# Attention block of a two-layer kernel: maxima written as float32 into the turned rows, attended sums taken out of PSUM by VectorE, a float32 output projection

## The chip, the cores and the metric

The kernel runs on one core of one Trainium2 chip. The metric is the device time of one execution in microseconds (us). Engines are named as in the profile: PE is TensorE (PEld its weight loads), DVE is VectorE, ACT is ScalarE, POOL is GpSimd, SP is SyncE, which issues most DMAs.

## What is computed

A residual stream of 1024 tokens (4 sequences of 256) by 256 channels goes through four blocks, each behind a layer norm: a Mamba-style scan, a mixture of experts, an attention block and a second, sparse mixture of experts. The change touches the attention block alone:

```python
Q = (X @ Wq.T + bq).reshape(B, S, H, d_head) * scale     # B, S = 4, 256; H = 16 heads of 16
K = (X @ Wk.T + bk).reshape(B, S, H, d_head) * scale
V = (X @ Wv.T + bv).reshape(B, S, H, d_head)
scores = jnp.einsum('bqhd,bkhd->bhqk', Q, K)
scores = jnp.where(causal[None, None], scores, -jnp.inf)
attn = jax.nn.softmax(scores.astype(jnp.float32), axis=-1).astype(X.dtype)
out = jnp.einsum('bhqk,bkhd->bqhd', attn, V).reshape(B, S, D)
return out @ Wo.T + bo
```

## The kernel before

`run_stages` runs the four blocks one after another. Each block consists of parts (`with nc.Block()`), at whose end all engines meet at a barrier. Within a part each engine has its own list of instructions, run in the order of the code, and engines wait for one another by semaphores only. Attention has three parts: the projections to Q, K and V (`attention_projections`), the loop over heads, and the output projection with the residual and the next layer norm (both in `attention_heads`).

**The loop over heads** has 32 units: one unit is one sequence with a pair of heads. To keep float32 accuracy with float16 products, Q and K are stacks of high and low float16 parts. One row of each stack (`PEAK_ROW`) is free: in K it holds the constant 64, and in Q it takes minus the row's maximum over 64, so that the product already has the maximum taken off. For unit n the work goes round all engines:

- PE, `scores(n)`: four products and two mask products into banks 0 to 3 (L2177, L2159).
- DVE, `peak(n)`: two maxima over the keys, negated (L2283), then a scaling of the 4 results by 1/64 into a column of the zeroed float16 tile `peak_rows` (L2289).
- PE, `turn_peaks(n)`: two products against a float16 identity turn that tile into rows in bank 7 (L2187).
- DVE, `augment(n)`: adds the rows to Q (L2296).
- PE, `turned_scores(n)`: the scores with keys on the partitions, into banks 4 and 5 (L2201, L2159).
- ACT: four exponentials, to float32 and float16 (L2266, L2269). POOL: the low float16 part of the probabilities, 128x768 (L2243), and in 8 of the units the output bias onto one tile of the residual (L2246).
- PE, `attend(n)`: 12 small products with V, whose last column of ones gives the sums (L2219, L2220), into bank 6, which a set of two units shares.
- ACT, `copy_outputs(s)` for each set: bank 6 to SBUF (L2256). DVE, `normalize(s)`: reciprocal of the sums (L2304), high plus low part (L2305), product of the two (L2310).

PE's order in turn n is turn_peaks(n), turned_scores(n-1), scores(n+2), attend(n-3). DVE's is peak(n+1), augment(n) and, in even n from 6 on, normalize. `attend` of a set's first unit waits until the copy has emptied bank 6.

**The output projection** turns the attended tile by 16 float32 transposes (L2333), splits it into high and low float16 (ACT L2350, DVE L2358) and makes six float16 products for each of 8 tiles (`three_products`, L179 to L181). DVE then adds to the residual (L2363) and makes the statistics of the next norm (L108, L112, L127).

Of the kernel before, what the change touches and what calls it, by code (L numbers as in the profile page):

```python
# [18 lines left out]
P = 128  # L19
# [1875 lines left out]
def attention(nc, G, loads):  # L1895
# [8 lines left out]
    with ExitStack() as stack:  # L1904
# [5 lines left out]
            "w_o_hi": kit.sb("w_o_hi", [P, KT, DIM], F16),  # L1910
            "w_o_lo": kit.sb("w_o_lo", [P, KT, DIM], F16),
            "masks": kit.sb("attention_masks", [P, 3, P], BF16),
            "ident16": kit.sb("attention_identity16", [P, P], F16),
# [7 lines left out]
def attention_projections(nc, G, kit, A, loads):  # L1921
    x, bank, ident = G["x"], G["bank"], G["ident"]
    v, w_o_hi, w_o_lo, masks = A["v"], A["w_o_hi"], A["w_o_lo"], A["masks"]
    select = kit.sb("attention_selections", [P, 4, 4, P], F16)
    raw, biases, stack_bias, bv = loads.raw, loads.biases, loads.stack_bias, loads.bv
    consts, w_o, s_w, s_small = loads.consts, loads.w_o, loads.s_w, loads.s_small
# [14 lines left out]
    s_wo = kit.sem("w_o_split")  # L1941
# [38 lines left out]
    with nc.Block() as block:  # L1980
        @block.gpsimd
        def _(pool):
# [18 lines left out]
            pool.wait_ge(s_const, 6)  # L2001
            pool.wait_ge(s_wo, 2)
# [73 lines left out]
        def _(pe):  # L2076
# [24 lines left out]
            pe.wait_ge(s_const, 6)  # L2101
# [14 lines left out]
def attention_heads(nc, G, kit, A, loads):  # L2116
    x, bank, banks, ident = G["x"], G["bank"], G["banks"], G["ident"]
    q, k, v, w_o_hi, w_o_lo = A["q"], A["k"], A["v"], A["w_o_hi"], A["w_o_lo"]
# [3 lines left out]
    peaks = kit.sb("minus_peaks", [P, 2, 2, 2])  # L2122
    peak_rows = kit.sb("peak_rows", [P, 2, 2, 2, ROWS], F16)
# [3 lines left out]
    sums = kit.sb("attended_and_sums", [P, 2, 2, 2 * SET, V_COLS])  # L2127
# [3 lines left out]
    at_hi = kit.sb("attended_turned_hi", [P, KT, TOKENS], F16)  # L2131
    at_lo = kit.sb("attended_turned_lo", [P, KT, TOKENS], F16)
# [4 lines left out]
    s_peak = kit.sem("peak_row_done")  # L2137
# [6 lines left out]
    s_copied = kit.sem("attended_copied")  # L2144
# [3 lines left out]
    s_at_hi = kit.sem("attended_hi_done")  # L2148
    s_at_lo = kit.sem("attended_lo_done")
# [4 lines left out]
    ident16 = A["ident16"][:]  # L2154
# [6 lines left out]
    with nc.Block() as block:  # L2161
# [5 lines left out]
        def _(pe):  # L2167
            def scores(n):
                b, pair = n // PAIRS, n % PAIRS
                if n >= 2:  # L2170
                    pe.wait_ge(s_peak, n - 1)
# [33 lines left out]
            def attend(n):  # L2205
# [4 lines left out]
                if w == 0 and s >= 1:  # L2210
                    pe.wait_ge(s_copied, s)
# [39 lines left out]
        def _(act):  # L2251
            def copy_outputs(s):
                act.wait_ge(s_pv, SET * (s + 1))
                if s >= 2:
                    act.wait_ge(s_part, 2 * (s - 1))
                act.activation(sums[:, s % 2].rearrange("p t h d -> p (t h d)"),  # L2256
                               bank[6][:, 0:4 * SET * V_COLS], ACT.Copy).then_inc(s_copied, 1)

            for n in range(UNITS):
                if n >= 4 and n % 2 == 0:  # L2260
                    copy_outputs((n - 4) // 2)
# [8 lines left out]
            copy_outputs(SETS - 2)  # L2270
            copy_outputs(SETS - 1)

        @block.vector
        def _(dve):
            dve.wait_ge(s_zero, 1)

            def peak(n):

                dve.wait_ge(s_s, n + 1)
                if n >= 2:  # L2280
                    dve.wait_ge(s_peak, n - 1)
# [33 lines left out]
            for n in range(UNITS):  # L2315
# [3 lines left out]
                if n >= 6 and n % 2 == 0:  # L2319
                    normalize((n - 6) // 2)  # L2320
# [206 lines left out]
```

## Time and profile before

| what | us |
|---|---|
| three timed runs: median (lowest, highest) | 691.04 (690.4, 693.96) |
| the profiled execution, its own time | 690.0 |
| its span, first to last instruction | 688.2 |
| busy over the span: PE / PEld / DVE | 549.0 / 320.0 / 425.2 |
| busy over the span: ACT / POOL | 279.4 / 328.1 |
| loop over heads, first to last instruction | 364.6 to 455.7 |
| output projection and norm, first PE instruction to barrier | 456.2 to 470.6 |
| sparse mixture of experts | from 470.7 |
| in the projections: GpSimd waits, before the first low part of V (L2007), for ScalarE | 2.83 |
| in the output projection: ScalarE's last copy (L2350), VectorE's last split (L2358), start and us | 459.89, 0.60; 460.52, 0.69 |
| VectorE's third, fourth and fifth add to the residual (L2363) start at | 462.12, 462.86, 463.58 |

The busy shares are means over stages with different limits. The part that the change touches lies between 326.7 and 470.6 us of the span, and each part starts when the slowest engine of the one before has reached the barrier. So a part is read by its own stretch of the trace: which engine has no idle time in it, and what the others wait for.

### The profile page before, as it was taken

To read this page: it belongs to the slowest core of one execution; us is meant where nothing else is said; L and a number is where in the kernel's file an instruction comes from. 1 tells how busy PE (TensorE), PEld (TensorE's weight loads), DVE (VectorE), ACT (ScalarE), POOL (GpSimd) and SP (SyncE) were. 2 spreads that over 40 slices of the span, in tenths; PEclk is the share of its full clock that TensorE was granted. 3 is DMA by queue.
4 is the path that set the end of the run, shared out by engine and by line. 5 is a ranking of instruction groups with operands and counts; after the bars stand their busy time and mean duration, and the time that the engine had idled before them with its cause. 6 is when DMAs were issued, how large, how long until landed. Compare 5 with 4: busy or idle time off the path is not lost. (4 is left out here: it accounts for less than half of the span.)

```text
span 688.2 us, 9671 instructions
## 1 busy us (share of the span) xinstructions
PE 549.0 (80%) x2893; PEld 320.0 (47%) x2893; DVE 425.2 (62%) x966; ACT 279.4 (41%) x614; POOL 328.1 (48%) x299
## 2 busy tenths in 40 slices
PE   2997799896767999992996766665498989999980
PEld 1443244343423444441645656565355556665650
DVE  6794887874532444445687999975854435555541
ACT  3678021111232443331896656641234434444440
POOL 2001995721222322332863757634036768877851
PEclk9999999999778999997998999987569999999996
DMA  7000000000097111130000000005668865554447
GB/s 238 1 1 22 25 0 1 0 1 0 1 223 198 47 46 46 47 110 0 2 0 6 2 1 1 1 2 176 188 227 221 231 156 85 85 84 81 80 55 206
DMA packets 37179, 49.86 MB, mean 72 GB/s; under 512 B 6808, under 2 KB 27432, under 8 KB 37136
## 3 DMA queue, kind: packets, MB, share of 16 engines
q1 hardware_dynamic: 24944, 34.46, 16.6%
q0 software_dynamic: 9024, 12.71, 11.0%
q10 hardware_dynamic: 3168, 2.16, 1.0%
q8 instruction: 22, 0.36, 0.2%
q14 instruction: 21, 0.17, 0.1%
HBM read 38.46 MB, written 10.85 MB: 72 GB/s over the span
## 5 line engine op out<-in xcount | busy, mean ns | idle before, releaser
L1483 POOL DMA_INDIRECT moe_sums_dram<-slot_out,slot_row x47 | 76.6, 1629 | 38.7 <-ACT slot_out L1552 24.9
L1816 PE MATMUL banks<-moe_gate_up,slot_x_turned 128*128 (+1 forms) x188 | 90.3, 602 | 0.0
L1010 POOL TENSOR_TENSOR moe_hidden<-moe_activated,moe_scores_spread 128x512 f32<-128x512 f32 x28 | 35.9, 1282 | 97.6 <-DVE moe_activated L1162 64.4
L1711 DVE TENSOR_SCALAR slot_gate<-banks 128x256 f32<-128x256 f32 x47 | 19.9, 424 | 79.6 <-PE banks L1816 79.6
L2243 POOL TENSOR_TENSOR probs_lo<-probs,probs_hi 128x768 f16<-128x768 f32 x32 | 52.5, 1643 | 30.8 <-ACT probs_hi L2269 30.5
L1475 POOL DMA_INDIRECT slot_x<-moe_rows_dram,slot_row x47 | 46.9, 998 | 38.1 <-DVE slot_row L1682 24.1
L569 PE MATMUL banks<-scaled_x,g_masked 128*128 128x512 f32 x112 | 56.7, 612 | 6.5 <-DVE banks L694 6.3
L1144 DVE TENSOR_TENSOR moe_hidden_lo<-moe_hidden,moe_hidden_hi 128x512 f16<-128x512 f32 x28 | 19.4, 692 | 60.7 <-ACT moe_hidden_hi L1036 60.7
L1534 ACT ACTIVATE slot_sigmoid<-slot_gate 128x256 f32<-128x256 f32 x47 | 19.6, 417 | 89.2 <-DVE slot_gate L1711 89.2
L179 PE MATMUL banks<-moe_xt_hi,moe_gate_up_hi 128*128 128x512 f16 x112 | 45.6, 407 | 9.0 <-DVE moe_activated L1162 9.0
L694 DVE TENSOR_TENSOR banks<-banks,target_factors 128x512 f32<-128x512 f32 x60 | 41.5, 691 | 17.7 <-PE banks L569 17.5
L1834 PE MATMUL banks<-moe_down,slot_hidden_turned 128*128 (+1 forms) x188 | 48.4, 380 | 1.4 <-ACT slot_hidden_turned L1540 1.4
L1816 PEld LDWEIGHTS banks<-moe_gate_up,slot_x_turned 128*128 128x128 f32 x188 | 36.2, 194 | 25.2 <-issue 23.2
L1834 PEld LDWEIGHTS banks<-moe_down,slot_hidden_turned 128*128 128x128 f32 x188 | 35.5, 190 | 25.9 <-issue 23.5
L1036 ACT ACTIVATE moe_hidden_hi<-moe_hidden 128x512 f16<-128x512 f32 x28 | 17.6, 630 | 72.4 <-POOL moe_hidden L1010 70.0
L180 PE MATMUL banks<-moe_xt_lo,moe_gate_up_hi 128*128 128x512 f16 x112 | 45.2, 404 | 0.0
L181 PE MATMUL banks<-moe_xt_hi,moe_gate_up_lo 128*128 128x512 f16 x112 | 45.0, 401 | 0.0
L2266 ACT ACTIVATE probs<-banks 128x384 f32<-128x384 f32 x64 | 31.9, 498 | 29.2 <-PE banks L2159 28.8
L769 POOL TENSOR_TENSOR g_masked<-pair_masks,g_scores 128x384 f32<-128x384 f32 (+1 forms) x16 | 17.9, 1134 | 52.8 <-ACT g_scores L655 52.8
L147 PE MATMUL banks<-identity,normed_x 128*128 128x128 f32 x64 | 14.4, 415 | 33.1 <-DVE normed_x L127 12.5
L2159 PE MATMUL banks<-attention_masks 128*128 128x256 bf16 x128 | 38.6, 302 | 0.0
L2283 DVE TENSOR_REDUCE minus_peaks<-banks 128x2 f32<-128x256 f32 x64 | 32.4, 546 | 4.8 <-PE banks L2159 4.7
(318 smaller groups left out, 1382.8 us busy)
## 6 DMA issues: line engine op xcount, KB each, us to landing
moe_gate_up<-moe_gate_up_dram SPq DMA_DIRECT2D x16, 512.0 KB, 4.8
moe_down<-moe_down_dram SPq DMA_DIRECT2D x16, 256.0 KB, 2.9
moe_raw_gate_up<-moe_gate_up_dram SPq DMA_DIRECT2D x14, 256.0 KB, 2.7
moe_scores_spread<-moe_scores_dram SPq DMA_DIRECT2D x4, 512.0 KB, 10.2
moe_raw_down<-moe_down_dram SPq DMA_DIRECT2D x14, 128.0 KB, 2.1
w_in_raw<-w_in_dram SPq DMA_DIRECT2D x2, 672.0 KB, 7.4
moe_sums_dram<-zero_rows SPq DMA_DIRECT2D x1, 1152.0 KB, 5.9
residual<-x_dram SPq DMA_DIRECT2D x4, 256.0 KB, 3.8
```

Source lines behind the costliest of these rows:

```text
L179: pe.matmul(out, w_hi, x_hi, start=start, stop=False, **kw)
L180: pe.matmul(out, w_hi, x_lo, start=False, stop=False, **kw)
L181: return pe.matmul(out, w_lo, x_hi, start=False, stop=stop, **kw)
L569: pe.matmul(acc(t), weights, scaled_of(n), start=first, stop=(k == 0), skip_group_check=True).then_inc(s_lvl, 1)
L694: dve.tensor_tensor(by_head(acc(t)), by_head(acc(t)), bc(factor, 2, HEAD_DIM), ALU.mult).then_inc(s_mul, 1)
L1010: pool.tensor_tensor(hid[:, h, :], act_out[:, h, :], row, ALU.mult).then_inc(s_hid, 1)
L1475: pool.indirect_dma_start(xg[:, j % 6, :], None, rows, bass.IndirectOffsetOnAxis(ap=slot_row[:, j:j + 1], axis=0)).then_inc(s_xg[j % 6], 16)
L1483: pool.indirect_dma_start(sums_dram[j % 2], bass.IndirectOffsetOnAxis(ap=slot_row[:, j:j + 1], axis=0), y[:, j % 4, :], None, compute_op=A ...
L1816: m = pe.matmul(out.rearrange("p (c f) -> p c f", f=P), xgt[:, j % 3, k, :], w_gu[:, bass.ds(4 * e, 4), k, :], start=False, stop=k == KT - 1)
L1834: m = pe.matmul(bank[6 + j % 2][:, 0:DIM], hid_t[:, j % 2, b, :], w_d[:, bass.ds(2 * e + b, 1), :].squeeze(1), start=b == 0, stop=b == 1)
L2159: return pe.matmul(out, ident_b, bc(m, 1, 2), start=False, stop=True, skip_group_check=True)
L2243: pool.tensor_tensor(probs_lo[:, n % 3], probs[:, n % 2], probs_hi[:, n % 3], ALU.subtract).then_inc(s_lo, 1)
```

## The change

The semaphores, buffers and instructions for four things are changed:

1. The two maxima of a unit are written, as float32, straight into a column of a zeroed float32 tile; the scaling instruction L2289 is gone. Two float32 transposes (mode transpose) turn that tile, and the addition to Q takes the factor 1/64 (a `scalar_tensor_tensor` in place of the `tensor_tensor`).
2. ScalarE's copy of bank 6 is gone. VectorE takes the reciprocal from PSUM, adds high and low part by a `tensor_reduce` over pairs in PSUM, and multiplies as before. TensorE's next set waits for VectorE's two reads in place of ScalarE's copy. `normalize` comes one unit earlier, in odd n from 5 on.
3. The output projection is done in float32: 16 products in place of 48, with one copy of each turned half by ACT and by DVE.
4. GpSimd no longer makes a float16 identity nor splits the output weights (in the projections part).

```diff
@@ attention_projections, gpsimd @@
-            pool.tensor_copy(A["ident16"][:], consts[:, 0, :]).then_inc(s_const, 1)
             pool.tensor_copy(masks[:], consts[:, 0:3, :]).then_inc(s_const, 1)
-            pool.tensor_copy(w_o_hi[:], w_o[:]).then_inc(s_wo, 1)
-            pool.wait_ge(s_wo, 1)
-            pool.tensor_tensor(w_o_lo[:], w_o[:], w_o_hi[:], ALU.subtract).then_inc(s_wo, 1)
@@ attention_heads, tensor @@
             def turn_peaks(n):
-                pe.wait_ge(s_peak, n + 1)
+                pe.wait_ge(s_max, 2 * (n + 1))
                 if n >= 1:
                     pe.wait_ge(s_aug, n)
                 for qt in range(2):
-                    m = pe.matmul(bank[7][:, P * qt:P * qt + P],
-                                  peak_rows[:, n % 2, qt].rearrange("p j e -> p (j e)"), ident16,
-                                  start=True, stop=True, skip_group_check=True)
+                    m = pe.transpose(bank[7][:, P * qt:P * qt + P],
+                                     peak_rows[:, n % 2, qt].rearrange("p j e -> p (j e)"), ident)
...
                 if w == 0 and s >= 1:
-                    pe.wait_ge(s_copied, s)
+                    pe.wait_ge(s_part, 2 * s)
@@ attention_heads, scalar @@
-            def copy_outputs(s):
-                act.wait_ge(s_pv, SET * (s + 1))
-                if s >= 2:
-                    act.wait_ge(s_part, 2 * (s - 1))
-                act.activation(sums[:, s % 2].rearrange("p t h d -> p (t h d)"),
-                               bank[6][:, 0:4 * SET * V_COLS], ACT.Copy).then_inc(s_copied, 1)
@@ attention_heads, vector @@
                 for qt in range(2):
-                    dve.tensor_reduce(peaks[:, n % 2, qt, :],
+                    dve.tensor_reduce(peak_rows[:, n % 2, qt, :, PEAK_ROW:PEAK_ROW + 1].squeeze(2),
                                       banks[:, 2 * (n % 2):2 * (n % 2) + 2, P * qt:P * (2 * qt + 1)],
                                       AX.X, ALU.max, negate=True).then_inc(s_max, 1)
-                dve.wait_ge(s_max, 2 * (n + 1))
-                if n >= 2:
-                    dve.wait_ge(s_turn, n - 1)
-                dve.tensor_scalar(peak_rows[:, n % 2, :, :, PEAK_ROW:PEAK_ROW + 1].squeeze(3), peaks[:, n % 2],
-                                  1.0 / PEAK_SCALE, 0.0, ALU.mult, ALU.add).then_inc(s_peak, 1)
...
-                dve.tensor_tensor(rows, rows, bank[7][:, 0:SEQ].rearrange("p (t n) -> p t n", n=P),
-                                  ALU.add).then_inc(s_aug, 1)
+                dve.scalar_tensor_tensor(rows, bank[7][:, 0:SEQ].rearrange("p (t n) -> p t n", n=P), 1.0 / PEAK_SCALE,
+                                         rows, ALU.mult, ALU.add).then_inc(s_aug, 1)
...
-                dve.wait_ge(s_copied, s + 1)
-                out = sums[:, s % 2]
+                dve.wait_ge(s_pv, SET * (s + 1))
+                out = bank[6][:, 0:4 * SET * V_COLS].rearrange("p (t h d) -> p t h d", t=2, d=V_COLS)
                 dve.reciprocal(inverse[:, s % 2], out[:, :, :, 2 * ATT_DIM:V_COLS]).then_inc(s_part, 1)
-                dve.tensor_tensor(sum_parts[:, s % 2], out[:, :, :, 0:ATT_DIM], out[:, :, :, ATT_DIM:2 * ATT_DIM],
-                                  ALU.add).then_inc(s_part, 1)
+                dve.tensor_reduce(sum_parts[:, s % 2].rearrange("p t h d -> p (t h) d"),
+                                  bank[6][:, 0:4 * SET * V_COLS].rearrange("p (h c) -> p h c", c=V_COLS)
+                                  [:, :, 0:2 * ATT_DIM].rearrange("p h (j d) -> p h d j", j=2),
+                                  AX.X, ALU.add).then_inc(s_part, 1)
...
-                if n >= 6 and n % 2 == 0:
-                    normalize((n - 6) // 2)
+                if n >= 5 and n % 2 == 1:
+                    normalize((n - 5) // 2)
@@ output projection, tensor and vector @@
-                    m = three_products(pe, bank[4 + i % 4][:, 0:DIM], at_hi[:, kt, t], at_lo[:, kt, t],
-                                       w_o_hi[:, kt, :], w_o_lo[:, kt, :], kt == 0, kt == KT - 1)
+                    m = pe.matmul(bank[4 + i % 4][:, 0:DIM], at[:, kt, t], w_o[:, kt, :], start=kt == 0,
+                                  stop=kt == KT - 1)
...
-                dve.tensor_tensor(at_lo[:, g % KT, t], turned_bank(g)[:], at_hi[:, g % KT, t],
-                                  ALU.subtract).then_inc(s_at_lo, 1)
+                dve.tensor_copy(at[:, 1, HALF * h:HALF * h + HALF], turned_bank(KT * h + 1)[:]).then_inc(s_at_dve, 1)
```

**VectorE's order, two units of the loop.** Before (line 2283 is `peak`, 2289 the scaling, 2296 `augment`, 2304 to 2310 `normalize`):

```order
L2283 TENSOR_REDUCE minus_peaks<-banks 128x2 [waits peak_row_done,scores_done]
L2283 TENSOR_REDUCE minus_peaks<-banks 128x2
L2289 TENSOR_SCALAR peak_rows<-minus_peaks 128x4 [waits peaks_turned,maximum_done]
L2296 TENSOR_TENSOR q_stacks<-q_stacks,banks 128x256 [waits peaks_turned]
L2304 RECIPROCAL inverse_sums<-attended_and_sums 128x8 [waits attended_copied]
L2305 TENSOR_TENSOR attended_parts_sum<-attended_and_sums 128x128
L2310 TENSOR_TENSOR attended<-attended_parts_sum,inverse_sums 128x2x64 [waits attended_part_taken]
L2283 TENSOR_REDUCE minus_peaks<-banks 128x2 [waits peak_row_done,scores_done]
```

The same place with the change:

```order
L2256 TENSOR_REDUCE minus_peak_columns<-banks 128x2 [waits peaks_turned,scores_done]
L2256 TENSOR_REDUCE minus_peak_columns<-banks 128x2
L2264 SCALAR_TENSOR_TENSOR q_stacks<-banks,q_stacks 128x256 [waits peaks_turned]
L2272 RECIPROCAL inverse_sums<-banks 128x8 [waits attended_done]
L2273 TENSOR_REDUCE attended_parts_sum<-banks 128x128
L2280 TENSOR_TENSOR attended<-attended_parts_sum,inverse_sums 128x2x64 [waits attended_part_taken]
L2256 TENSOR_REDUCE minus_peak_columns<-banks 128x2 [waits peaks_turned,scores_done]
```

The scaling has left the list, and the sum and the reciprocal now read bank 6 (`banks` is all of PSUM).

**TensorE's order, one turn of the loop up to the first product of `attend`, where that is a set's first unit.** Before:

```order
L2187 MATMUL banks<-attention_identity,peak_rows 128x128 [waits q_augmented,peak_row_done]
L2187 MATMUL banks<-attention_identity,peak_rows 128x128
L2201 MATMUL banks<-q_stacks,k_stacks 128x256 [waits probs_hi_done,q_augmented]
...
L2159 MATMUL banks<-attention_masks 128x2x128
L2177 MATMUL banks<-k_stacks,q_stacks 128x128 [waits peak_row_done]
...
L2159 MATMUL banks<-attention_masks 128x2x128
L2219 MATMUL banks<-v_parts_and_ones,probs_hi 128x33 [waits attended_copied,probs_lo_done]
```

With the change:

```order
L2172 MATMUL banks<-identity,minus_peak_columns 128x128 [waits q_augmented,maximum_done]
L2172 MATMUL banks<-identity,minus_peak_columns 128x128
L2185 MATMUL banks<-q_stacks,k_stacks 128x256 [waits probs_hi_done,q_augmented]
...
L2144 MATMUL banks<-attention_masks 128x2x128
L2162 MATMUL banks<-k_stacks,q_stacks 128x128 [waits maximum_done]
...
L2144 MATMUL banks<-attention_masks 128x2x128
L2203 MATMUL banks<-v_parts_and_ones,probs_hi 128x33 [waits attended_part_taken,probs_lo_done]
```

The order stays; the first product of `attend` now waits for two VectorE reads (`attended_part_taken`) where it waited for ScalarE's copy.

## Rows read from the trace of the kernel before

**Rows 1.** Windows: us; busy PE, PEld, DVE, ACT, POOL (count); PEclk, DMA share, GB/s.

```profile
400.00:448.00 48.00, 32.72 (x477) 28.08 (x475) 46.15 (x97) 31.88 (x82) 32.95 (x23) 0.95 0.01 2
...
448.00:456.00 8.00, 3.38 (x62) 2.58 (x62) 5.38 (x14) 4.76 (x13) 4.97 (x3) 0.82 0.00 0
```

**Rows 2.** Groups by line and shape, 364 to 456 us: busy us, mean ns, idle before.

```profile
L2289 DVE TENSOR_SCALAR peak_rows<-minus_peaks 128x4 f16<-128x4 f32 x32 | 24.2, 756 | 1.1
...
L2305 DVE TENSOR_TENSOR attended_parts_sum<-attended_and_sums 128x128 f32<-128x128 f32 x16 | 9.1, 567 | 0.0
...
L2310 DVE TENSOR_TENSOR attended<-attended_parts_sum,inverse_sums 128x128 f32<-128x128 f32 x16 | 9.3, 582 | 0.5
...
L2283 DVE TENSOR_REDUCE minus_peaks<-banks 128x2 f32<-128x256 f32 x32 | 13.3, 415 | 4.8 <-PE banks L2159 4.7
...
L2243 POOL TENSOR_TENSOR probs_lo<-probs,probs_hi 128x768 f16<-128x768 f32 x32 | 52.5, 1643 | 30.8 <-ACT probs_hi L2269 30.5
...
L2246 POOL TENSOR_TENSOR residual<-residual,bo_rows 128x256 f32<-128x256 f32 x8 | 5.9, 735 | 0.0
```

**Rows 3.** The additions of line 2296: duration min/median/max, first and last start.

```profile
L2296 DVE TENSOR_TENSOR q_stacks<-q_stacks,banks x32: 406/407/415, 368.3 to 448.7; 128x256 f16<-128x256 f16 x32
```

**Rows 4.** VectorE in order of time (start us, us), nothing held up.

```profile
443.21 0.41 DVE L2296 TENSOR_TENSOR q_stacks<-q_stacks,banks 128x256 f16<-128x256 f16 x1
...
443.54 0.19 DVE L2304 RECIPROCAL inverse_sums<-attended_and_sums 128x8 f32<-128x8 f32 x1
...
443.65 0.24 DVE L2305 TENSOR_TENSOR attended_parts_sum<-attended_and_sums 128x128 f32<-128x128 f32 x1
...
443.93 0.29 DVE L2310 TENSOR_TENSOR attended<-attended_parts_sum,inverse_sums 128x128 f32<-128x128 f32 x1
...
444.13 1.01 DVE L2283 TENSOR_REDUCE minus_peaks<-banks 128x2 f32<-128x256 f32 x2
...
445.18 0.76 DVE L2289 TENSOR_SCALAR peak_rows<-minus_peaks 128x4 f16<-128x4 f32 x1
```

**Rows 5.** GpSimd and VectorE in order of time, a stretch in which VectorE is held up.

```profile
403.36 3.40 POOL L2243 TENSOR_TENSOR probs_lo<-probs,probs_hi 128x768 f16<-128x768 f32 x2 [0.36 <-ACT probs_hi L2269]
...
403.71 1.33 DVE L2289 TENSOR_SCALAR peak_rows<-minus_peaks 128x4 f16<-128x4 f32 x1
```

**Rows 6.** Who waited for whom: us in total, times, longest.

```profile
POOL probs_lo L2243 <- ACT probs_hi L2269: 30.5, 25, 6.3
...
ACT probs L2266 <- PE banks L2159: 28.8, 23, 3.6
...
PE banks L2187 <- DVE q_stacks L2296: 24.1, 19, 2.8
```

**Rows 7.** One turn of TensorE's loop in order of time; attend's first and last product.

```profile
406.72 0.18 PE L2219 MATMUL banks<-v_parts_and_ones,probs_hi 128*128 128x33 f16 x1
...
407.00 0.18 PE L2220 MATMUL banks<-v_parts_and_ones,probs_lo 128*128 128x33 f16 x1
...
409.39 0.41 DVE L2296 TENSOR_TENSOR q_stacks<-q_stacks,banks 128x256 f16<-128x256 f16 x1
...
409.91 0.13 PEld L2187 LDWEIGHTS banks<-attention_identity,peak_rows 128*128 128x128 f16 x2 [2.84 <-DVE peak_rows L2289]
...
411.05 0.27 PE L2159 MATMUL banks<-attention_masks 128*128 128x256 bf16 x1
```

**Rows 8.** Elsewhere in the kernel: the forms nearest to those that the change adds.

```profile
L721 DVE SCALAR_TENSOR_TENSOR residual<-banks,rms_rstd,residual 128x256 f32<-128x256 f32 x8 | 3.8, 476 | 4.6 <-PE banks L594 4.6
...
L1655 DVE SCALAR_TENSOR_TENSOR first_keys<-banks,first_key_lift 128x128 f32<-128x128 f32 x1 | 0.3, 291 | 0.0
...
L538 PEld LDWEIGHTS banks<-identity,xbc x12: 141/141/143, 65.3 to 67.5; 128*128 128x128 f32 x12
...
L594 PE MATMUL banks<-w_out,y_turned 128*128 128x256 f32 x64 | 15.4, 384 | 1.8 <-DVE residual L721 1.8
```

**Rows 9.** VectorE in order of time at the start of the output projection.

```profile
461.13 0.74 DVE L2363 TENSOR_TENSOR residual<-residual,banks 128x256 f32<-128x256 f32 x2
```

More of the change, by code:

```diff
@@ L1922, in attention_projections @@
     x, bank, ident = G["x"], G["bank"], G["ident"]
[L1923 removed]
+    v, masks = A["v"], A["masks"]
     select = kit.sb("attention_selections", [P, 4, 4, P], F16)
     raw, biases, stack_bias, bv = loads.raw, loads.biases, loads.stack_bias, loads.bv
[L1926 removed]
+    consts, s_w, s_small = loads.consts, loads.s_w, loads.s_small
     w_hi = kit.sb("w_qkv_hi", [P, KT, QKV], F16)
@@ L2099, in _ @@
                 m.then_inc(s_mm, 1)
-            pe.wait_ge(s_const, 6)
+            pe.wait_ge(s_const, 5)
             pe.wait_ge(s_lo, UNITS)
@@ L2117, in attention_heads @@
     x, bank, banks, ident = G["x"], G["bank"], G["banks"], G["ident"]
-    q, k, v, w_o_hi, w_o_lo = A["q"], A["k"], A["v"], A["w_o_hi"], A["w_o_lo"]
+    q, k, v, w_o = A["q"], A["k"], A["v"], loads.w_o
     UNITS = BATCHES * PAIRS
@@ L2121, in attention_heads @@
     SETS = UNITS // SET
-    peaks = kit.sb("minus_peaks", [P, 2, 2, 2])
-    peak_rows = kit.sb("peak_rows", [P, 2, 2, 2, ROWS], F16)
+    peak_rows = kit.sb("minus_peak_columns", [P, 2, 2, 2, ROWS])
     probs = kit.sb("probs", [P, 2, 2, SPAN])
@@ L2147, in attention_heads @@
     s_at = kit.sem("attended_turned")
-    s_at_hi = kit.sem("attended_hi_done")
-    s_at_lo = kit.sem("attended_lo_done")
+    s_at_act = kit.sem("attended_turned_saved_by_scalar")
+    s_at_dve = kit.sem("attended_turned_saved_by_vector")
     s_out = kit.sem("attention_projected")
@@ L2170, in scores @@
                 if n >= 2:
-                    pe.wait_ge(s_peak, n - 1)
+                    pe.wait_ge(s_max, 2 * (n - 1))
                 for jj in range(2):
@@ L2318, in _ @@
                 augment(n)
-                if n >= 6 and n % 2 == 0:
-                    normalize((n - 6) // 2)
-            for s in range(SETS - 3, SETS):
+                if n >= 5 and n % 2 == 1:
+                    normalize((n - 5) // 2)
+            for s in range(SETS - 2, SETS):
                 normalize(s)
@@ L2336, in _ @@
             for i in range(TILES):
-                pe.wait_ge(s_at_lo, KT * (i // 4 + 1))
+                pe.wait_ge(s_at_act, i // 4 + 1)
+                pe.wait_ge(s_at_dve, i // 4 + 1)
                 if i >= 4:
@@ L2347, in _ @@
         def _(act):
-            for g in range(HALVES * KT):
-                act.wait_ge(s_at, g + 1)
-                act.activation(at_hi[:, g % KT, HALF * (g // KT):HALF * (g // KT) + HALF], turned_bank(g)[:],
-                               ACT.Copy).then_inc(s_at_hi, 1)
+            for h in range(HALVES):
+                act.wait_ge(s_at, KT * h + 1)
+                act.activation(at[:, 0, HALF * h:HALF * h + HALF], turned_bank(KT * h)[:],
+                               ACT.Copy).then_inc(s_at_act, 1)
         @block.vector
         def _(dve):
-            for g in range(HALVES * KT):
-                t = slice(HALF * (g // KT), HALF * (g // KT) + HALF)
-                dve.wait_ge(s_at_hi, g + 1)
-                dve.tensor_tensor(at_lo[:, g % KT, t], turned_bank(g)[:], at_hi[:, g % KT, t],
-                                  ALU.subtract).then_inc(s_at_lo, 1)
+            for h in range(HALVES):
+                dve.wait_ge(s_at, KT * h + 2)
+                dve.tensor_copy(at[:, 1, HALF * h:HALF * h + HALF], turned_bank(KT * h + 1)[:]).then_inc(s_at_dve, 1)
             for i in range(TILES + 2):
```

20 lines of the change are left out of this document (3 added, 17 removed).

## Prediction

> **What bounds the kernel now.** I first read the busy time by windows. In the loop over heads VectorE is busy 46.15 of 48 us, while PE has 32.72, ACT 31.88 and POOL 32.95 [rows 1]. So VectorE has no idle time, and the others wait: POOL 30.5 us for the exponentials, ACT 28.8 us for the turned scores, PE 24.1 us for the addition to Q [rows 6]. The loop's pace is the distance between additions: the first of 32 starts at 368.3, the last at 448.7 [rows 3]; 80.4 us over 31 steps is 2.59 us a unit.
>
> Next I asked which VectorE work is real, by the groups by shape. The scaling L2289 handles 4 numbers per partition and takes 756 ns on average, 32 times, 24.2 us in all. L2305 and L2310 take 567 and 582 ns, 9.1 and 9.3 us [rows 2]. Where nothing holds them up the last two take 0.24 and 0.29 us [rows 4]. So 9.1 - 16 x 0.24 = 5.3 us and 9.3 - 16 x 0.29 = 4.7 us is waiting inside the instruction. The scaling's free time I estimate at 0.2 us, as the reciprocal of 8 numbers takes 0.19 [rows 4]: 24.2 - 6.4 = 17.8 us. That is 27.8 us, 0.87 us a unit. What they wait for shows in order of time: POOL runs two subtractions from 403.36 to 406.76, the first of them to about 405.0, and the scaling, begun at 403.71, ends at 405.04 [rows 5]. All three stretched instructions have every input and output in SBUF. The addition, with one input in PSUM, takes 406 to 415 ns in all 32 cases [rows 3]. So an SBUF-only VectorE instruction that starts under a POOL subtraction lasts until that ends.
>
> **The change part by part.** The free VectorE list of two units, by starts [rows 4]: addition to reciprocal 0.33, reciprocal to sum 0.11, sum to product 0.28, product to maxima 0.20, maxima to scaling 1.05. With about 0.08 from the scaling to the addition this is 2 x (1.05 + 0.08 + 0.33) + 0.59 = 3.51, or 1.76 a unit; plus 0.87 gives 2.63 against the measured 2.59, so the picture closes.
>
> *Scaling removed.* 0.08 us and 0.56 us of waiting a unit go. The addition now follows the maxima, without the wait for their end; I take 1.0 from maxima to addition.
>
> *Factor 1/64 in the addition.* The nearest rows: a three-operand form of 128x256 with a scalar from SBUF takes 476 ns; one of 128x128 takes 291 [rows 8], just what the plain product of 128x128 takes (0.29, rows 4). The factor is a constant, so I take no surcharge; the ends are 0 and 0.07 x 32 = 2.2 us.
>
> *The sum of parts as a reduction in PSUM.* It reads 256 numbers, as the first maximum does, which takes 415 ns [rows 2]; I take that, plus 0.03 to the product: 0.45 in place of 0.28. Ends: 0.29 (by its 128 results) and 0.83 (if a pair costs twice), or -2 and +6.4 us over 15.5 pairs. With an input in PSUM it should not be held, like the addition. The reciprocal stays at 0.19. The product L2310 keeps three SBUF operands and can still be held.
>
> VectorE's list for two units becomes 2 x (1.0 + 0.33) + 0.11 + 0.45 + 0.20 = 3.42, 1.71 a unit.
>
> *The copy.* ACT loses 16 copies while it waits for PE anyway [rows 6]: nothing. But the wait of `attend` moves. The copy came before ACT's exponentials of the next unit; the two VectorE reads come behind `augment` of the same turn. PE's first product of a set stands behind them, and behind that product stands the next turning. This closes a loop over two units: reciprocal 0.11, reduction 0.42, semaphore 0.11 (the addition ended at 409.80, PE went on at 409.91), twelve products about 0.35 (406.72 to 407.00 and the last one's start-up), PE from the turning to the last mask product 411.32 - 409.91 = 1.41 [rows 7], the maxima 1.01 and the addition 0.41 [rows 4], and 0.05 more to start the maxima. *The float32 turning* adds to it: a float32 weight load takes 141 ns at full clock [rows 8], two float16 ones 0.13 together [rows 7]; I take 0.15, from 0 to 0.3. Sum 4.0 us, or 2.0 a unit: what is late next is PE's scores, by the new wait.
>
> *What is left of the holding.* Beside PE's part of that loop VectorE has the product, and then maxima and addition, 1.5 us against 2.05, so the product may be held for 0.5 us at no cost. POOL needs 1.643 a unit and 8 x 0.735 in all [rows 2], 1.83 a unit. It is thus busy about 0.86 of the time; held for anything between 0 and 1.64 us, the product costs on average 0.86 x (1.14 x 1.14 / 2) / 1.64 = 0.34 a pair. 4.34 is close to 2.15 a unit (VectorE's sum bears 1.71, POOL's 1.83). 31 x 2.15 = 66.7, **13.7 us less** than 80.4. Head and tail of the loop I leave: the tail is ACT's and POOL's last units [rows 1], and what the copy gives back there the reduction takes.
>
> *Output projection.* VectorE's unbroken list starts with the add at 461.13 [rows 9], behind the last split, which waited for ACT's copy of 0.60. Now VectorE copies that bank itself when ACT's copy began: **0.5 us less**. PE's two float32 products per tile cost at most 2 x 0.384 [rows 8] against the 0.72 between two of VectorE's adds (table above): the ends are -0.6 and +1.
>
> *GpSimd's three fewer instructions* lie ahead of its 2.83 us wait for ScalarE (table above), which covers them; they would count for nothing even then, since DVE and ACT reach that barrier last.
>
> Sum: 690.0 of the profiled execution less 14.2 is 675.8. The median of the runs is 1.0 higher than that execution: **676.8 us**.
>
> **The rivals.**
> 1. *The held product falls in gaps.* POOL's work is set off by the same loop, so the phase may lock where it does not hurt. The free pairs of rows 4 speak for it. Then 2.0 a unit: 62.0, 18.9 less in all, 672.1.
> 2. *Locked the bad way.* The product is now the only instruction that can be held, and nothing held ahead of it puts it in step with POOL's gaps, as the scaling did. If it starts just after a subtraction each time it loses 1.4 us, 4.0 + 1.4 - 0.5 = 4.9 a pair, 2.45 a unit: 76.0, 4.9 less, 686.1. A double-cost reduction would stand between, at about 683.
> 3. *The clock falls: slower.* TensorE was granted 0.95 in the loop [rows 1]. At half clock a turn of PE's list (1.14 us of issue, 0.3 of `attend` [rows 7], 0.15) costs 3.2 us in place of 1.6 and is the bound, 1.05 a unit worse than 2.15. The float32 transposes replace float16 products, so they are the place where this could start. It decides from 14 of 31 units on; at 60% of them it is +19.5 - 14.2, so 696.3. Against it: PE will idle less than before, and all other products stay. The Trainium skill's page "TensorE: Matmul & The Clock Gate", Part 4, holds that a transpose-mode matmul does not count as PE-busy for the clock. By that rule this rival is the one that comes true if the rest of the turn is too little.
> 4. *The wait does not go.* If writing to SBUF is what is held, the maxima would now be stretched in the scaling's place, since they write the same tile. Against it: they wrote SBUF before and stayed at 415 ns [rows 2]. Then about 690.
>
> A rule of the Trainium skill against the reduction: the page "VectorE: DVE Perf Modes", in its perf-mode table, has `tensor_reduce` only at the basic rate and calls it, further on, the slowest VectorE operation, to be restructured on a hot path. By that page alone the price is that of 256 inputs, which the sum has already; the row of the maxima agrees at 415 ns.
>
> **How the numbers follow.** Forecast 0.50, rival 1 0.17, rival 2 with the double-cost reduction 0.22, rival 3 0.05, rival 4 0.06. The range leaves out 3, 4 and the far side of 2: 669 (rival 1 with the low ends of reduction and turning) to 686. A measurement of this kernel can tell about 0.5%, 3.5 us, from no change: faster 0.89, same 0.06, slower 0.05.
>
> **What would show it.** In the loop: additions 2.15 us apart (62 to 70 us from first to last); no scaling; maxima still 415 and about 680 ns; the sum a reduction of 0.4 us with the same least and greatest time; only L2280, the product, between 0.29 and 1.9 us; PE waiting for VectorE's reduction at the first product of a set; granted clock still over 0.9. VectorE with short idle times before the maxima, ended by PE. The first add of the projection about 4.4 us after its first transpose in place of 4.9, and nothing changed behind the barrier. The forecast is wrong if the reduction takes over 0.6 us, if the product is held for more than 1 us on average, or if the clock in the loop is below 0.8.

## The result, and the profile with the change

| | before | with the change |
|---|---|---|
| median of four runs (lowest, highest), us | 690.72 (690.37, 693.96) | 669.51 (667.62, 671.2) |
| ratio, 95% interval | | 0.9711 (0.9674 to 0.9749) |
| profiled execution, its span | 690.0, 688.2 | 667.6, 665.8 |
| loop: first to last addition to Q | 368.3 to 448.7 = 80.4 | 368.2 to 427.4 = 59.2 |
| last addition to first transpose of the output part | 7.5 | 7.3 |
| output part: first transpose to the next part's first GpSimd instruction | 456.2 to 470.8 = 14.6 | 434.7 to 450.2 = 15.5 |
| from there to the end of the span | 217.4 | 215.6 |

The change is 2.9% faster. It lies in the loop over heads: 21.2 us less. The output part gives back 0.9. The last 1.8 us are no part of the change: the same sparse mixture, untouched, took 218.9 us in a later execution of the changed kernel and 223.0 in one of its variants.

The windows of the changed kernel (us; busy PE, PEld, DVE, ACT, POOL with counts; PEclk, DMA share, GB/s), which answer to [rows 1]:

```profile
400.00:425.00 25.00, 23.40 (x332) 19.60 (x332) 24.57 (x60) 21.11 (x52) 23.80 (x18) 1.00 0.01 2
425.00:432.00 7.00, 4.48 (x82) 3.48 (x79) 4.76 (x11) 5.47 (x14) 6.26 (x5) 0.95 0.01 2
```

Before, only VectorE was full. Now VectorE is busy 24.57 of 25 us, GpSimd 23.80, TensorE 23.40 and ScalarE 21.11, so four engines are nearly full. The granted clock is 1.00 where it was 0.95.

The groups by shape, which answer to [rows 2], and the line of the additions, which answers to [rows 3]:

```profile
L2256 DVE TENSOR_REDUCE minus_peak_columns<-banks 128x2 f32<-128x256 f32 x32 | 13.3, 416 | 4.8 <-PE banks L2144 4.8
...
L2264 DVE SCALAR_TENSOR_TENSOR q_stacks<-banks,q_stacks 128x256 f16<-128x256 f32 x32 | 13.1, 411 | 0.6 <-PE banks L2172 0.6
...
L2280 DVE TENSOR_TENSOR attended<-attended_parts_sum,inverse_sums 128x128 f32<-128x128 f32 x16 | 13.1, 820 | 0.5
...
L2273 DVE TENSOR_REDUCE attended_parts_sum<-banks 128x128 f32<-128x256 f32 x16 | 5.9, 370 | 0.0
...
L2227 POOL TENSOR_TENSOR probs_lo<-probs,probs_hi 128x768 f16<-128x768 f32 x32 | 52.5, 1646 | 8.9 <-ACT probs_hi L2244 8.6
...
L2172 PE MATMUL banks<-identity,minus_peak_columns 128*128 128x128 f32 x64 | 13.7, 297 | 2.5 <-DVE q_stacks L2264 1.7 <-DVE minus_peak_columns L2256 0.5
```

```profile
L2264 DVE SCALAR_TENSOR_TENSOR q_stacks<-banks,q_stacks x32: 406/408/425, 368.2 to 427.4; 128x256 f16<-128x256 f32 x32
```

```profile
L2273 DVE TENSOR_REDUCE attended_parts_sum<-banks x16: 365/370/373, 377.6 to 433.4; 128x128 f32<-128x256 f32 x16
```

The scaling is gone, with the 24.2 us it took. The maxima stay at 416 ns, the addition with its factor at 411. The sum as a reduction takes 370 ns, and no case is stretched (365 to 373 ns). The product is the one instruction still held: 820 ns on average against 291 free, longer than before (582).

VectorE in order of time, two units, answering to [rows 4]:

```profile
403.80 1.01 DVE L2256 TENSOR_REDUCE minus_peak_columns<-banks 128x2 f32<-128x256 f32 x2
404.73 0.41 DVE L2264 SCALAR_TENSOR_TENSOR q_stacks<-banks,q_stacks 128x256 f16<-128x256 f32 x1
405.06 0.19 DVE L2272 RECIPROCAL inverse_sums<-banks 128x8 f32<-128x8 f32 x1
405.18 0.37 DVE L2273 TENSOR_REDUCE attended_parts_sum<-banks 128x128 f32<-128x256 f32 x1
405.58 0.51 DVE L2280 TENSOR_TENSOR attended<-attended_parts_sum,inverse_sums 128x128 f32<-128x128 f32 x1
406.01 1.01 DVE L2256 TENSOR_REDUCE minus_peak_columns<-banks 128x2 f32<-128x256 f32 x2
406.94 0.41 DVE L2264 SCALAR_TENSOR_TENSOR q_stacks<-banks,q_stacks 128x256 f16<-128x256 f32 x1
407.54 1.02 DVE L2256 TENSOR_REDUCE minus_peak_columns<-banks 128x2 f32<-128x256 f32 x2 [0.19 <-PE banks L2144]
408.48 0.41 DVE L2264 SCALAR_TENSOR_TENSOR q_stacks<-banks,q_stacks 128x256 f16<-128x256 f32 x1
408.81 0.20 DVE L2272 RECIPROCAL inverse_sums<-banks 128x8 f32<-128x8 f32 x1
408.93 0.37 DVE L2273 TENSOR_REDUCE attended_parts_sum<-banks 128x128 f32<-128x256 f32 x1
```

From reciprocal to reciprocal 3.75 us for two units. From maxima to addition it is 0.93, from addition to reciprocal 0.33, from the sum to the product 0.40. The maxima at 407.54 waited 0.19 us for PE. TensorE in the same stretch, from the first product of a set:

```profile
405.69 0.18 PE L2203 MATMUL banks<-v_parts_and_ones,probs_hi 128*128 128x33 f16 x1 [0.16 <-DVE attended_parts_sum L2273]
...
405.99 0.42 PE L2172 MATMUL banks<-identity,minus_peak_columns 128*128 128x128 f32 x2
...
407.23 0.27 PE L2144 MATMUL banks<-attention_masks 128*128 128x256 bf16 x1
```

The next set's first product starts at 409.45, so 3.76 us lie between two of them.

Who waits for whom (us in total, times, longest), answering to [rows 6]:

```profile
ACT probs L2241 <- PE banks L2144: 10.3, 22, 3.2
POOL probs_lo L2227 <- ACT probs_hi L2244: 8.6, 13, 5.9
DVE minus_peak_columns L2256 <- PE banks L2144: 4.8, 8, 2.2
...
PE banks L2172 <- DVE q_stacks L2264: 1.7, 5, 0.5
...
PE banks L2203 <- DVE attended_parts_sum L2273: 1.3, 6, 0.3
```

GpSimd's wait fell from 30.5 to 8.6 us, of which one of 5.9 is the start; PE's for the addition from 24.1 to 1.7. The wait that the change brings in, PE for VectorE's sum, is 1.3 us in six places.

The output part, first TensorE, then VectorE:

```profile
438.12 7.08 PE L2313 MATMUL banks<-w_o,attended_turned 128*128 128x256 f32 x32
```

```profile
439.20 0.42 DVE L2332 TENSOR_TENSOR residual<-residual,banks 128x256 f32<-128x256 f32 x1 [0.17 <-PE banks L2313]
440.06 0.42 DVE L2332 TENSOR_TENSOR residual<-residual,banks 128x256 f32<-128x256 f32 x1 [0.44 <-PE banks L2313]
440.40 0.42 DVE L108 BATCH_NORM_STATS2 norm_stats<-residual 128x6 f32<-128x256 f32 x1
440.93 0.42 DVE L2332 TENSOR_TENSOR residual<-residual,banks 128x256 f32<-128x256 f32 x1
```

The first addition to the residual comes 4.52 us after the first transpose (434.68), before it was 4.9. But then the additions wait for TensorE and come 0.86 us apart, not 0.72: the code's 16 float32 products are 32 records of about 7.08 / 32 = 0.22 us each, so each float32 product of 128x256 takes two of them.

### The profile page after: what moved, and what is told of

Its sections match the earlier page's. It is cut to its first block and busy times, and to the rows that moved or that the text cites. A ratio compares the mean times of both kernels' runs of the same rounds, so it can differ in the third digit from the quotient of the medians.

```text
span 665.8 us, 9543 instructions
## 1 busy us (share of the span) xinstructions
PE 548.1 (82%) x2877; PEld 319.5 (48%) x2877; DVE 402.4 (60%) x932; ACT 274.4 (41%) x596; POOL 326.3 (49%) x296
## 5 line engine op out<-in xcount | busy, mean ns | idle before, releaser
L147 PE MATMUL banks<-identity,normed_x 128*128 128x128 f32 x64 | 14.3, 418 | 34.1 <-DVE normed_x L127 14.2
L2144 PE MATMUL banks<-attention_masks 128*128 128x256 bf16 x128 | 35.4, 277 | 0.0
L517 POOL TENSOR_TENSOR scaled_x<-x_tok,source_factors 128x512 f32<-128x512 f32 x28 | 29.8, 1076 | 11.2 <-PE banks L569 11.2
```

The lines of the kernel that those rows point to most:

```text
L2144: return pe.matmul(out, ident_b, bc(m, 1, 2), start=False, stop=True, skip_group_check=True)
```

## The experiments

Each was timed in rounds with the kernel before on the same chip, three groups of four (medians of before there 688.65, 691.45 and 690.22). "Loop" is the distance from the first to the last addition in the one profiled execution of each kernel. The loop of the change alone was seen three times, twice in the change (59.2, 58.8) and once with the float16 projection (59.1), so 0.4 us is what the loop differs by itself.

| kernel | median us | ratio to before (95%) | loop us |
|---|---|---|---|
| before | 690.72 | 1 | 80.4 |
| scaling reads PSUM | 680.55 | 0.9871 (0.983 to 0.9912) | 70.5 |
| part 1 alone | 679.74 | 0.9861 (0.9822 to 0.99) | 68.1 |
| part 2 alone | 687.07 | 0.9976 (0.9939 to 1.0014) | 77.8 |
| parts 1 and 2 | 668.42 | 0.9687 (0.9649 to 0.9724) | 59.1 |
| sum in PSUM | 672.82 | 0.9746 (0.9679 to 0.9812) | 57.8 |
| no bias additions | 669.25 | 0.9661 (0.9599 to 0.9722) | 58.1 |
| turned twice | 672.91 | 0.9723 (0.9664 to 0.9781) | 61.5 |
| reads early | 668.19 | 0.9683 (0.9612 to 0.9753) | 58.4 |
| the change again | 671.23 | 0.9731 (0.9696 to 0.9766) | 58.8 |
| bias early | 671.89 | 0.9719 (0.9684 to 0.9753) | 59.0 |
| three together | 666.76 | 0.9652 (0.9621 to 0.9683) | 56.1 |
| all four | 663.25 | 0.9596 (0.956 to 0.9631) | 54.4 |

**1. Is the scaling's time a hold by GpSimd?** The kernel before, with the maxima in free columns of their own score bank:

```diff
-    peaks = kit.sb("minus_peaks", [P, 2, 2, 2])
+    peaks = banks[:, 0:4:2, SPAN:SPAN + 4].rearrange("p a (b c) -> p a b c", b=2)
```

> The kernel before, with one edit: the two maxima of a unit are written to free columns of their own score bank in PSUM instead of SBUF, so the scaling of 4 numbers reads PSUM and writes SBUF. Instruction count and order stay. Theory (an instruction with only SBUF operands that starts under a GpSimd subtraction lasts until that ends): the scaling falls from 756 ns on average to 0.2 to 0.25 us with hardly any spread; the sum and the product still have only SBUF operands and may be held more than before; additions to Q come 2.1 to 2.3 us apart in place of 2.59; time 9 to 15 us less, 676 to 682. Rival (the scaling's time is its two semaphore waits, or the time is TensorE's): the scaling stays over 0.6 us and the time stays at 690 to 691.

Its groups by shape:

```profile
L2305 DVE TENSOR_TENSOR attended_parts_sum<-attended_and_sums 128x128 f32<-128x128 f32 x16 | 12.1, 757 | 0.0
L2310 DVE TENSOR_TENSOR attended<-attended_parts_sum,inverse_sums 128x128 f32<-128x128 f32 x16 | 12.0, 750 | 0.5
...
L2289 DVE TENSOR_SCALAR peak_rows<-banks 128x4 f16<-128x4 f32 x32 | 5.6, 175 | 1.1
```

The same 32 scalings, at the same place in the list and behind the same semaphores, take 175 ns in place of 756 (174 to 177, before 175 to 1382), and the loop is 9.9 us shorter. Only the place of their input changed. The rival is out. The loop did not get the whole 18.6 us back: the sum and the product, still with operands in SBUF alone, went from 567 and 582 to 757 and 750 ns, 5.7 us together, and VectorE waited 3.2 us longer for TensorE's scores. The whole kernel is 8.1 us faster than the one before in the same rounds, a little under the 9 to 15 expected.

In the kernel before, the 24 scalings that took over 0.5 us all start under a GpSimd subtraction and end with it, to within 0.05 us; the 8 free ones start under none. But the prediction's rule, that an instruction with operands in SBUF alone is held, is too wide. The reciprocal has all of them in SBUF too and was never held, though 5 of the 16 start under a GpSimd instruction:

```profile
L2304 DVE RECIPROCAL inverse_sums<-attended_and_sums x16: 189/193/204, 382.3 to 455.0; 128x8 f32<-128x8 f32 x16
```

```profile
405.28 0.19 DVE L2304 RECIPROCAL inverse_sums<-attended_and_sums 128x8 f32<-128x8 f32 x1
405.39 1.52 DVE L2305 TENSOR_TENSOR attended_parts_sum<-attended_and_sums 128x128 f32<-128x128 f32 x1
```

Both lie under the second of the two subtractions of [rows 5], which ends at 406.76. Which kinds of instruction are held beyond those seen here stays open.

**2. and 3. Each part of the loop alone.** Part 1 is the first item of the change on the kernel before, part 2 the second.

> The kernel before with part 1 of the change alone (maxima as float32 into the turned rows, float32 turning, factor in the addition); the copy by ScalarE, the sum and the product from SBUF and the float16 output projection stay. Theory: most of the gain comes from here: additions 2.0 to 2.25 us apart, 11 to 18 us less, 673 to 680; sum and product together held at least as long as before (0.6 us a set). Rival (each part gives its share of removed instruction time only, 0.08 us of scaling a unit): 687 to 689.

> The kernel before with part 2 alone (sum and reciprocal out of PSUM by VectorE, no copy by ScalarE, one unit earlier). The scaling stays. Theory: the sum is no longer held (0.37 us, no spread), but what the sum and product did not wait the scaling does, and the new wait of TensorE comes in: 0 to 6 us less, 685 to 691. Rival (gains add up by instruction): the 5.3 us that the sum was held for go in full and nothing comes back, 685 or less.

The groups of part 1 alone, then of part 2 alone, then two of the waits of part 2 alone:

```profile
L2298 DVE TENSOR_TENSOR attended_parts_sum<-attended_and_sums 128x128 f32<-128x128 f32 x16 | 14.7, 918 | 0.0
...
L2303 DVE TENSOR_TENSOR attended<-attended_parts_sum,inverse_sums 128x128 f32<-128x128 f32 x16 | 13.4, 838 | 0.6
```

```profile
L2278 DVE TENSOR_SCALAR peak_rows<-minus_peaks 128x4 f16<-128x4 f32 x32 | 19.3, 605 | 1.1
...
L2301 DVE TENSOR_TENSOR attended<-attended_parts_sum,inverse_sums 128x128 f32<-128x128 f32 x16 | 13.2, 825 | 0.5
```

```profile
PEld banks L2219 <- POOL probs_lo L2243: 20.1, 16, 1.8
PE banks L2219 <- DVE attended_parts_sum L2294: 14.4, 13, 1.6
```

Part 1 alone takes 12.3 us from the loop, part 2 alone 2.6 (its ratio is not distinguishable from 1). Of the whole kernel part 1 takes 8.9 us in the same rounds, less than the 11 to 18 expected. Together they take 21.3, which is 6.4 more than the sum. The reason stands in the rows. Where one instruction is freed, the others meet GpSimd more often: in part 1 alone the sum and the product are held to 918 and 838 ns, (0.351 + 0.256) x 16 = 9.7 us more than before. In part 2 alone the scaling still takes 605 ns and the product 825, and TensorE waits 14.4 us for the sum. The expectation had the scaling take over what the sum no longer waits. It was the product that did (from 582 to 825); the scaling was held less than before (from 756). With both parts the product alone is left. The rival of the second of these runs, that the sum's 5.3 us go in full, does not fit the 2.6 us of the loop; its whole time (687.07 against 685 or less) can't decide it.

**4. The change without its float32 projection.**

> The kernel before with parts 1 and 2 together; the output projection stays in float16 with its three products, and GpSimd makes the split of its weights. So it is the change without its float32 projection. Theory: the float32 projection costs 1 us, because each float32 product is two passes of 0.215 us, 0.86 us a tile in place of 0.65, slower than VectorE's 0.72: this kernel is 0.5 to 1.5 us faster than the change, about 668.5 or 22 us below before. Rival (forecast on record: the projection gives 0.5 us): this kernel is 0.5 us slower than the change.

The loop is the same (59.1). The kernel is 20.2 us faster than the one before in the same rounds, where 22 were expected, and the output part takes 433.6 to 448.1, 14.5 us, in place of 15.5. VectorE there, third and fourth addition:

```profile
439.42 0.40 DVE L2347 TENSOR_TENSOR residual<-residual,banks 128x256 f32<-128x256 f32 x1
...
440.16 0.39 DVE L2347 TENSOR_TENSOR residual<-residual,banks 128x256 f32<-128x256 f32 x1
```

They are 0.74 apart again. Over all executions the output part takes 14.3 to 14.8 us in float16 (seven kernels, the one before among them) and 15.3 to 16.3 in float32 (seven kernels, the change among them). So the float32 projection costs about 1 us. The longest, 16.3, are the two in which the clock stayed at 0.50 for over 1 us of the float32 products, and their 32 records took 7.9 and 8.0 us in place of 7.08. The medians come from different groups of rounds and can't tell 1 us; the spans of the part can.

**5. to 8. What sets the pace of the changed loop?** Four kernels, each the change with one edit: the sum in PSUM, so that nothing on VectorE can be held; no bias additions on GpSimd; the turning issued twice; the two reads ahead of the addition.

```diff
# sum in PSUM
-    sum_parts = kit.sb("attended_parts_sum", [P, 2, 2, 2 * SET, ATT_DIM])
+    sum_parts = bank[0][:, SPAN:SPAN + P].rearrange("p (t h d) -> p t h d", t=2, d=ATT_DIM)
...
+                if n >= 8 and n % 2 == 0:
+                    pe.wait_ge(s_norm, (n - 6) // 2)
# no bias additions
-                if n % 3 == 2 and n // 3 < TILES:
-                    pool.tensor_tensor(x[:, n // 3, :], x[:, n // 3, :], loads.bo[:], ALU.add).then_inc(s_bo, 1)
# turned twice
-                for qt in range(2):
+                for qt in (0, 1, 0, 1):
# reads early (take_parts: the reciprocal and the sum of normalize)
                     peak(n + 1)
+                if n >= 5 and n % 2 == 1:
+                    take_parts((n - 5) // 2)
                 augment(n)
```

> The change, with the sum of parts written to free columns of score bank 0 in PSUM in place of SBUF, so that the last instruction that GpSimd can hold (the product, 820 ns on average, 291 at least) has one input in PSUM. Theory: the pace of the changed loop, 1.91 us a unit, is set by the circle of VectorE's reads of the attended bank, TensorE's next products, the next scores and maxima, 3.8 us for two units, in which the product does not lie; the product falls to 0.3 us without spread and the additions stay 1.85 to 1.91 apart: 0 to 1.5 us less than the change. Rival (the holding still sets the pace): at least 3 us less, because VectorE's own list is 3.2 us for two units.

> The change without GpSimd's eight additions of the output bias to the residual (they are left out, so the result lacks this bias). Theory as above (the circle of VectorE and TensorE): GpSimd, 98 of 100 busy, is only just not the bound, 0 to 1.5 us less. Rival (GpSimd is now the bound, 1.83 us a unit and nearly no idle time): 6.0 us of its work are gone, 3 to 6 us less.

> The change with each of the two float32 turnings of a unit issued twice (the same result; two more transposes a unit on TensorE, about 0.17 to 0.2 us at full clock). Theory of the circle: one turning lies on it for two units, 15.5 x 0.2 = 3 us more; 2 to 4 us slower than the change, additions about 2.0 us apart. Rival (GpSimd or the holding is the bound, TensorE has room): under 1 us.

> The change with VectorE's two reads of the attended bank (reciprocal and sum) moved from behind the addition to Q to ahead of it, in the same turn; the product stays behind it. It takes TensorE's wait for them away, and puts 0.5 us between maxima and addition. Theory of the circle: TensorE no longer waits for the sum, the circle shrinks to about 3.55 us, and GpSimd's 3.7 us becomes the bound: additions 1.83 to 1.88 us apart, 1 to 2.5 us less than the change. Rival (the 0.5 us later addition delays the next turning by as much): 0 to 3 us more.

The product of the first, in its groups:

```profile
L2284 DVE TENSOR_TENSOR attended<-banks,inverse_sums 128x128 f32<-128x128 f32 x16 | 4.7, 291 | 0.6
```

It is free (291 ns), 8.4 us of VectorE's time are gone, and the loop is 1.4 us shorter. Without the bias additions GpSimd has 6.0 us less to do, and the loop is 1.1 shorter. With the reads ahead, PE's wait for them is gone and the loop is 0.8 shorter. Turning twice lengthens it by 2.3 us, in the expected band. But that run does not single out the circle, as TensorE itself became full:

```profile
400.00:425.00 25.00, 24.75 (x349) 21.82 (x348) 24.55 (x58) 20.22 (x51) 23.30 (x17) 1.00 0.01 2
```

No rival of these four that named one sole limit came true. But the circle was not the sole limit either: the kernel that cuts it gained 0.8 us of the 1 to 2.5 expected. The whole times of these four don't differ from the change beyond their intervals; the statements rest on the loops, one execution each, and the 0.8 is only twice what the loop differs by itself.

**9. to 12. Several limits at once.** The change again for comparison, the bias additions moved into GpSimd's idle time in the projections, and two kernels that combine the edits on the float16 projection: the reads and the bias early (three with that projection), and these with the sum in PSUM (four).

```diff
             clear_rest(1)
+            for i in range(TILES):
+                pool.tensor_tensor(x[:, i, :], x[:, i, :], loads.bo[:], ALU.add).then_inc(s_bo, 1)
             pool.wait_ge(s_rest, 2)
+            pool.wait_ge(s_bo, TILES)
```

> The change itself once more, on the chip and in the rounds of the three kernels beside it, so that they can be compared with it. 0.969 to 0.973 of the kernel before, additions 1.91 us apart.

> The change with GpSimd's eight bias additions moved to the end of its list in the projections, where it stands idle before the barrier. Complete result. Theory by now: three limits lie within 0.1 us of each other in the changed loop (GpSimd 1.83 us a unit, the circle about 1.88, TensorE's own list 1.65 with one turning), so lifting one gives little: additions 1.87 to 1.88 apart, 0.5 to 1.5 us less than the change, and the projections no longer than before. Rival (the additions hold VectorE up or end late there): the barrier ahead of the loop comes later and the gain is lost.

> The two loop parts of the change with the float16 output projection, the bias additions early and the two reads ahead of the addition to Q. Theory of three close limits: with GpSimd's 0.19 us a unit and TensorE's wait both gone, VectorE's list with the held product is next, 3.23 + 0.6 = 3.8 for two units, or less where the product is held less: loop 55 to 57.5 us in place of 59.2, output projection 1 us shorter: 2 to 5 us less than the change. Rival (each limit alone was already gone in the single runs): as in the best of them, 58, so 1 to 2 us less in all.

> As the one beside it, and also with the sum of parts in PSUM, so that nothing on VectorE can be held in the loop. Theory: the next limit is GpSimd's subtraction of 1.65 us and TensorE's list of about 1.65: additions 1.68 to 1.75 apart, loop 52 to 54.5 us, 6 to 8 us less than the change. Rival (another limit, such as ScalarE with 4 exponentials of 0.375, or the exchange of banks between TensorE and ScalarE, lies just under 1.87): loop 57 us or more.

The windows of the last:

```profile
372.00:400.00 28.00, 27.86 (x404) 23.31 (x401) 24.60 (x69) 25.71 (x64) 26.03 (x16) 1.00 0.01 2
400.00:420.00 20.00, 20.00 (x292) 16.60 (x290) 17.91 (x50) 18.29 (x46) 18.40 (x13) 1.00 0.01 2
```

The bias additions fit where GpSimd was idle (356.75 to 362.2, the barrier 2.5 us later), and alone change nothing: 59.0 us against 58.8, where 0.5 to 1.5 less was expected. Together the edits do: 56.1 us, and 54.4 with nothing held, 1.75 a unit. The three single effects on the loop (1.4, 1.1 or nothing for the bias, 0.8) sum to 2.2 to 3.3 us; together they give 4.4 to 4.8. All four is the fastest kernel of this study: 663.25 us, 0.9596 of before, against 0.9731 for the change in the same rounds, intervals apart. In it TensorE is busy 47.85 of 48 us and has become the fullest engine. What of that is its own list and what its exchange of banks with ScalarE was not tried. The expectation of 6 to 8 us less held by the medians (8.0), the loop was at its slow end. The two profiled executions differ by 5.4 us, of which the loop has 4.4 and the output part 0.6, so part of the 8.0 is no effect of the edits.

## Why the prediction came out as it did

- **What bounds the kernel** (VectorE's list, a third of it holding by GpSimd): right, and shown by run 1, in which the input's place alone took the time away. As a rule for all instructions with operands in SBUF alone it was too wide, by the reciprocal. The Trainium skill's page "SBUF — State Buffer", section "SBUF: two separate sides", describes it as an exclusive lock on a pair of ports shared by the two engines, which a whole instruction keeps, and names VectorE instructions with two SBUF inputs or in a two-port mode. The trace agrees: the product with two inputs is held (820 ns), with one of them in PSUM it is not (291), and the reciprocal with its one input is not (193). The scaling has one input too and was held; whether it ran in a two-port mode, no run shows.
- **Scaling, addition, sum**: right. The factor costs nothing (408 ns in the median, before 407), the low end. The reduction took 370 ns, where 415 was taken and 290 to 830 was the range.
- **The circle over VectorE and TensorE**: this term was mis-sized. It was put at 4.0 us for two units. The working had added the durations of maxima and addition (1.01, 0.41), where successive VectorE instructions overlap in the trace and only starts count (0.93, 0.33). With these two and 0.40 for the reduction, and TensorE's terms as forecast, the sum is 3.84. Read whole in the changed trace, from 405.69 to 409.45, the circle took 3.76: 0.30 for the twelve products, 1.51 from the turning to the end of the last mask product, 0.04 to the maxima, 0.94, 0.33, 0.12 and 0.37 for VectorE's four steps, and 0.15 until TensorE goes on (from the rows above). TensorE's own last mask product ended at 409.41, so in that turn its list is as long as the circle. The measured pace is 59.2 / 31 = 1.91 a unit, 3.82 for two.
- **The held product**: held, as forecast, for 0.820 - 0.291 = 0.53 us on average. But its price of 0.34 us a pair was mis-sized: it is hidden almost wholly beside TensorE's part, as run 5 frees it and gains 1.4 / 15.5 = 0.09 a pair. This term (0.25 too high) and the circle (0.18) make up most of the difference between the 13.7 us forecast for the loop (4.34 a pair) and the 21.2 measured (3.82).
- **Rival 1** (2.0 a unit, 672.1) was nearer than the forecast, but not for its reason: the product did not fall into gaps, it was held and hidden. The measured 669.51 is 7.3 us below the forecast and lies at the edge of the range, 0.5 us above the low end. That it still lies inside is partly luck: the output part, forecast with the wrong sign, took 1.4 us more than forecast. The 1.8 us behind it, which are no part of the change, went the other way. Rival 2 is out. Rival 4 is out: the maxima stayed at 416 ns.
- **Rival 3** (the clock): out, granted 1.00 in the loop, and also with four transposes a unit instead of two. The forecast's own reason held: TensorE idles less. The loop can't show what transposes count for, since the other products alone keep the engine busy. The 16 float32 transposes of the output part can. In the "three together" kernel TensorE does nothing else from 433.61 on:

```profile
433.61 3.32 PE L2321 MATMUL banks<-identity,attended 128*128 128x128 f32 x16 [1.41 <-PEq L2163]
436.96 0.28 PE L179 MATMUL banks<-w_o_hi,attended_turned_hi 128*128 128x256 f16 x1
```

The granted clock there is 0.50 (1.2 GHz) from 433.60 to 436.40 and 1.00 (2.4 GHz) from 436.60 on, before the first ordinary product. In the change again it rose in the same way, from 0.50 before 436.20 to 1.00 after 436.40, where the first ordinary product starts at 436.39. The rule of the Trainium skill that the prediction cites for this rival (page "TensorE: Matmul & The Clock Gate", Part 4, that transpose mode does not count as busy for the clock) is not borne out by these two rises; the measurement decides.
- **Output projection**: the sign was wrong. The first addition came 0.4 us earlier, as worked out, but "PE's two float32 products per tile cost at most 2 x 0.384" missed that each leaves two records. The row of the forecast had it: 64 records [rows 8] for 8 tiles of 4 products. Four records, 0.215 us from start to start, are 0.86 a tile, over VectorE's 0.72. The part took 0.9 us more in place of 0.5 less, near the far end of the stated bounds.
- **GpSimd's fewer instructions, the copy**: GpSimd still stands idle for 8.0 us ahead of its first instruction in the loop's part, before for 8.3, and the first addition comes at 368.2, before at 368.3. So the former gave nothing, as forecast. What the copy alone gives, no run separates. From the last addition to the output part it is 7.3 us in place of 7.5.

## What to carry to other kernels

- An instruction of a few numbers that takes 0.75 us on average and 0.17 at least is waiting inside itself. Look at its spread and at what GpSimd does at that moment, and move one operand to PSUM. Free all such instructions together, as the others take up part of what one gives back (5.7 of 18.6 us here).
- On a circle between engines, add starts, not ends; and once four engines are over 80% busy, as here, a single relief may give little (at most 1.4 us of this loop) and several together more (4.4).
- Count the records of an operation against its calls in the code before taking its mean duration as its price.

## What was not expected of the hardware

- The two records of a float32 product: 128x256 in float32 is two of 0.22 us at full clock, so 0.43 us, against 0.11 for one float16 product of the same shape, by the starts in the kernel before's output part; three float16 products are cheaper (0.33).
- A reduction over pairs from PSUM, 256 numbers in and 128 out, took 370 ns, less than the 416 of a maximum over the same number of inputs.
- A reciprocal of 128x8 from SBUF to SBUF was never held by GpSimd (189 to 204 ns in 16 cases, one of them from 405.28 on under a subtraction), where a scaling of 128x4 from SBUF took up to 1382 ns.
- TensorE's granted clock rose from 0.50 to 1.00 while the engine ran float32 transposes alone.
